# An adaLN, auto-correlation and mixture-of-LoRA kernel: the transpose of h moves from behind base chunk 5 to behind base chunk 6

## The chip, the cores and the metric

The kernel runs on one core of a Trainium2 chip. The metric is the device time of one execution in microseconds (us), as the median of several runs. Profiles are of one execution each.

## The reference

The input x is 64 samples of 64 channels by 1024 values. Two residual layers follow each other. What they compute, cut to its core:

```
# layer 1: a rank-16 adapter chosen by sample, then auto-correlation
Bx   = einsum('bni,bri->bnr', x, B[attn_id])            # rank 16
z    = einsum('bnr,bor->bno', Bx, A[attn_id])
corr = irfft(rfft(z) * conj(rfft(z)))                   # along the 1024 values
w, delay = top_k(corr, 6);  w = softmax(w)
x    = x + sum_k w[k] * roll(z, -delay[k])
# layer 2: mixing of channels, then a linear layer with 8 rank-16 experts, top 2
x2   = einsum('bct,bcd->bdt', x, mix_w[mix_id])
h    = einsum('nd,erd->ner', x2, A_stack) * combine     # combine: top 2 of softmax(x2 @ W_router.T)
x    = x + x2 @ W_base.T + b_base + 2 * einsum('ner,eor->no', h, B_stack)
```

## The kernel before

**Tiles.** The 4096 rows (64 samples by 64 channels) are cut into 32 tiles of 128 rows. The work is a software pipeline written out by hand, with a stream of instructions for each engine and semaphores between them. Nothing reorders it: each engine does its own stream from the first row to the last, and a wait holds up all that stands behind it there.

**Slots.** `slot(s, u, i)`, for s from 3 to 34, works on several tiles at once: the adapter and the spectrum of tile s, the delays and rolled additions of tile s-1 (`last`), the mixing of tile m = s-2, and the router, the linear layer and the experts of tile t = s-3. u is s modulo 4. The samples' adapter matrices are prepared for a group g of four tiles at a time, a piece in each slot: u = 0 transposes A and folds it on GpSimd (`folds`), u = 1 transposes the folds back (`fold_transposed`, copied by ScalarE in `fold_out`), u = 2 computes the spectrum of A, u = 3 transposes B. Tiles t = 2, 6, 10, 14, 18 and 22 have their linear layer in a slot with u = 1 and such a preparation.

**TensorE in a slot.** `project(t)` computes h and the router's logits into h_ps. Then `base(t, c)` follows for c = 0 to 7, the linear layer in eight chunks of the inner dimension. A chunk is six matmuls of 512 columns: two halves of the output, and three products each, of values split into a high and a low part. The smaller steps of the other tiles stand between the chunks: `x_transposed`, `b_times_x`, `bx_repeated`, `spectrum` (L597, behind chunk 4), `adapter_out` (L604, behind chunk 5), `h_transposed` (L644). Behind chunk 7 come `experts(t)` (six matmuls into o_ps), `mixed(m)` (L628, 16 passes into x_ps) and `correlation(s)` (c_ps).

**The chain of h.** VectorE's `router(t, 1)` multiplies h_ps with the routing weights into `hc` (L1102). `h_transposed` waits for it on TensorE. ScalarE copies the result to `ht_hi` (L927), VectorE subtracts that to get `ht_lo` (L1012), and `experts` waits for `ht_lo`:

```python
def h_transposed(t):
    pe.wait_ge(hc_out, t + 1)
    pe.transpose(ht_ps, hc, ident).then_inc(ht_mm, 1)
def experts(t):
    pe.wait_ge(ht_l, t + 1)
```

**What stands around it.** On ScalarE `ht_hi` stands between the copy of y (L873) and `y_store` (two DMA issues and a sum of squares, L880), then comes `eo_high` (L887), which waits for the powers on GpSimd (L1281 to L1289), and in u = 1 then `fold_out` (L795). On VectorE `ht_lo` stands behind `add_rolled(last, 1)`, ahead of `add_rolled(last, 2)`, `eo_low` and the addition of the output. `mixed(m)` in u = 1 waits for `fold_out`, since both use x_ps.

Of the kernel before, what the change touches and what calls it, by code (L numbers as in the profile page):

```python
# [135 lines left out]
def tiles(nc, v):  # L136
# [6 lines left out]
    with ExitStack() as ctx:  # L143
# [193 lines left out]
        def has_attn(s):  # L337
            return s < NT

        def has(t):  # L340
            return 0 <= t < NT

        def has_group(g):
            return g < NG
# [150 lines left out]
        def _(pe):  # L495
# [15 lines left out]
            def a_transposed(g):  # L511
                pe.wait_ge(a_side, g + 1)
                transposed(x_ps, [a_perm[:, j, :] for j in range(KC)]).then_inc(at_ps, 1)

            def fold_transposed(g):
                pe.wait_ge(f2, 5 * g + 5)
                transposed(x_ps, [fold2[:, j // 2, (j % 2) * P:(j % 2 + 1) * P] for j in range(KC)]
                           ).then_inc(ft_ps, 1)

            def a_spectrum(g, odd):  # L520
                if not odd:
                    pe.wait_ge(ft_out, g + 1)

                def mm(dst, c, at0, width, start=False, stop=False, rows=P):
                    return pe.matmul(dst, ft[0:rows, c, :], dft_m[0:rows, at0:at0 + width], start=start, stop=stop,  # L525
                                     skip_group_check=True)

                ev, od = x_ps[:, 0:512], x_ps[:, 512:1024]
                sines = 2 * NCE

                if not odd:
                    mm(ev[:, 0:NCE], 0, 0, NCE, start=True)
                    mm(ev[:, 0:NCE], 1, NCE, NCE)
                    mm(ev[:, 0:NCE], 4, DCOLS - NCE, NCE, rows=TR)
                    mm(ev[:, Q:2 * Q], 4, sines, Q)
                    mm(ev[:, Q:2 * Q], 5, sines + Q, Q, stop=True)
                    return
                mm(od[:, 0:Q], 2, sines + 2 * Q, Q, start=True)
                mm(od[:, 0:Q], 3, sines + 3 * Q, Q)
                mm(od[:, Q:2 * Q], 6, sines + 4 * Q, Q)  # L540
                mm(od[:, Q:2 * Q], 7, sines + 5 * Q, Q, stop=True).then_inc(sp_ps, 1)
# [20 lines left out]
            def b_transposed(g, src=b_raw, dst=x_ps):  # L562
                pe.wait_ge(b_in, (g + 1) * 16 * GS)
                transposed(dst, [src[:, j * P:(j + 1) * P] for j in range(KC)]).then_inc(bt_ps, 1)


            def x_transposed(s, half):
                rows = row[s % NROW]
                if half == 0:
                    pe.wait_ge(row_in[s % NROW], (s // NROW + 1) * 16)  # L570
                    if s > 0:
                        pe.wait_ge(y_free, s)
                for c in range(4 * half, 4 * half + 4):
                    last = pe.transpose(t_ps[:, c * P:(c + 1) * P], rows[:, c * P:(c + 1) * P], ident)  # L574
                last.then_inc(xt_ps, 1)

            def b_times_x(s, u, i):
                if u == 0:
                    pe.wait_ge(bt_out, i + 1)
                for c in range(KC):  # L580
                    if c % 4 == 0:
                        pe.wait_ge(xt_out, 2 * s + 1 + c // 4)
                    q = c % BG
                    last = pe.matmul(bx_ps[q * TR:(q + 1) * TR, :], bt[:, c, u * TR:(u + 1) * TR], xt[:, c, :],
                                     start=c < BG, stop=c >= KC - BG)
                last.then_inc(bx_mm, 1)

            def bx_repeated(s):
                pe.wait_ge(bx_out, s + 1)
                pe.matmul(s_ps, repeat, bx, start=True, stop=True).then_inc(s_mm, 1)  # L590

            def spectrum(s, u, i):
                pe.wait_ge(adapter_in[u % 2], adapter_loads(u, i))
                pe.wait_ge(s_lo, s + 1)
                pe.wait_ge(xt_out, 2 * s + 2)
                for c in range(KC):
                    last = pe.matmul(t_ps[:, c * P:(c + 1) * P], adapter[u % 2][:, L + c * P:L + (c + 1) * P],  # L597
                                     s_t[:, :], start=True, stop=True)
                last.then_inc(spec_mm, 1)

            def adapter_out(s, u):
                pe.wait_ge(sq_out, s + 1)
                for h in range(2):
                    last = pe.matmul(t_ps[:, h * 512:(h + 1) * 512], s_t[:, :],  # L604
                                     adapter[u % 2][:, h * 512:(h + 1) * 512], start=True, stop=True)
                last.then_inc(y_mm, 1)
# [26 lines left out]
            def project(t):  # L633
                if t > 0:
                    pe.wait_ge(ht_l, t)
                for c in range(KC):
                    if c % 4 == 0:
                        pe.wait_ge(x2_f, 2 * t + 1 + c // 4)
                    last = pe.matmul(h_ps[:, 0:HW], x2[:, c, :], aw[:, c, :], start=c == 0, stop=c == KC - 1)  # L639
                last.then_inc(h_mm, 1)  # L640
# [5 lines that stand above are left out]
            def base(t, c):  # L646
                if c % 4 == 0:
                    pe.wait_ge(x2_l, 2 * t + 1 + c // 4)
                if c == 0 and t > 0:
                    pe.wait_ge(out_add, t)  # L650
                for h in range(2):
                    cols = slice(h * 512, (h + 1) * 512)
                    three(o_ps[:, cols], [((x2_hi[:, c, :], x2_lo[:, c, :]),
                                           (wt_hi[:, c, cols], wt_lo[:, c, cols]))], c == 0, False)
# [30 lines left out]
            def slot(s, u, i):  # L685
                t, m, g = s - LAG, s - LAG + 1, i + 1
                attn, ffn, prep = has_attn(s), has(t), has_group(g)
                if ffn:
                    project(t)
                for c in range(KC):  # L690
                    if ffn:
                        base(t, c)
                    if c == 0 and attn:
                        x_transposed(s, 0)
                        x_transposed(s, 1)
                    if c == 2 and attn:
                        b_times_x(s, u, i)
                    if c == 2 and u in (0, 2) and prep and ffn:
                        pe.wait_ge(x2_l, 2 * t + 2)
                    if c == 2 and u == 0 and prep:  # L700
                        a_transposed(g)
                    if c == 3 and attn:
                        bx_repeated(s)
                    if c == 3 and u == 2 and prep:
                        a_spectrum(g, False)
                    if c == 4 and attn:
                        spectrum(s, u, i)
                    if c == 4 and u == 2 and prep:
                        a_spectrum(g, True)
                    if c == 4 and u == 3 and prep:  # L710
                        b_transposed(g)
                    if c == 6 and u == 1 and prep:
                        fold_transposed(g)
                    if c == 5 and attn:
                        adapter_out(s, u)
                    if c == 5 and ffn:
                        h_transposed(t)
                if ffn:
                    experts(t)
                if has(m):  # L720
                    if prep and u == 0:
                        pe.wait_ge(at_out, 2 * g + 2)
                    if prep and u == 1:
                        pe.wait_ge(ft_out, g + 1)
                    if prep and u == 2:
                        pe.wait_ge(g_h, 2 * g + 2)
                        pe.wait_ge(g_lo_sp, g + 1)
                    if prep and u == 3:
                        pe.wait_ge(bt_out, g + 1)
                    mixed(m)  # L730
                if attn:
                    correlation(s)
# [54 lines left out]
            correlation(2)  # L787
            pe.wait_ge(w_l, 16)
            slots(slot, FILL)


# [545 lines left out]
```

## Time and profile before

| | before |
|---|---|
| median of 3 runs | 863.77 us (860.15 to 866.63) |
| the profiled execution | 866.46 us |
| its span, from the first to the last instruction | 864.6 us |
| its mean granted TensorE clock | 0.968 of full speed |
| TensorE matmul busy | 91% of the span |
| VectorE busy | 76% |
| GpSimd busy | 58% |
| ScalarE busy | 38% |

The first 104 us or so fill the pipeline and prepare the weights. From there to about 818 us the slots follow each other with a pattern that repeats every four, and the last three tiles of the linear layer run alone to the end. Times in the trace are in us from the span's start. Matmuls overlap: their start-to-start distance is shorter than their duration.

### The profile page before, as it was taken

The numbers are of one execution on the slowest core, as the hardware profiler recorded it, in microseconds if no ns is written. First come the engines' busy times: TensorE is split into PE (matmuls) and PEld (weight loads), VectorE is DVE, ScalarE is ACT, GpSimd is POOL, SyncE is SP. The second block draws the span as 40 slices with busy tenths as digits, with TensorE's granted clock in tenths as the row PEclk, the third lists the DMA queues.
The fourth block names the chain that finished last, engine by engine and source line by source line (L and its number), as shares of the span: only waits on it lengthen the run. The fifth ranks groups of instructions, "written<-read, shape, count | busy, mean of one in ns | idle before, by whom it ended". The sixth has DMA issues, their size and how long they took to land.

```text
span 864.6 us, 14435 instructions
## 1 busy us (share of the span) xinstructions
PE 787.2 (91%) x4828; PEld 655.8 (76%) x4828; DVE 660.5 (76%) x1387; ACT 330.4 (38%) x624; POOL 503.7 (58%) x447
## 2 busy tenths in 40 slices
PE   2957799899998999999998999899998999999897
PEld 2745677688787887788877888688777887877686
DVE  1266798878888787878788787878788788888852
ACT  3454444333434344233434344333433432333211
POOL 0123467846575667846675766846566664566521
PEclk9776899999999999999999999999999999999999
DMA  7769587768976787778877787778877677875621
GB/s 215 219 183 248 200 257 232 241 220 242 273 230 220 230 247 237 249 227 242 249 241 237 226 245 248 245 225 250 225 221 246 212 236 234 256 239 185 195 74 49
DMA packets 65661, 193.48 MB, mean 224 GB/s; under 512 B 13548, under 2 KB 23180, under 8 KB 62484
## 3 DMA queue, kind: packets, MB, share of 16 engines
q0 software_dynamic: 23040, 83.90, 32.3%
q1 hardware_dynamic: 31988, 72.93, 29.6%
q10 hardware_dynamic: 10560, 35.75, 10.6%
q8 instruction: 38, 0.62, 0.3%
q14 instruction: 35, 0.29, 0.1%
HBM read 117.82 MB, written 50.33 MB: 194 GB/s over the span
## 4 chain that ended last, share of the span: by engine, by line
PE 49%; POOL 18%; DVE 12%; issue 5%; ACT 4%; DMA 3%; ACTq 0%; POOLq 0%; DVEq 0%
PE o_ps L501 25%; POOL turn L1285 5%; PE h_ps L639 5%; PE x_ps L525 4%; PE c_ps L501 4%; PE x_ps L628 3%; POOL rolled L1262 3%; POOL eo L1288 3%; POOL eo L1289 3%; POOL row L1246 2%; DMA rolled<-y_d,off 2%; DVE row L1071 2%; PE t_ps L597 2%; PE t_ps L574 2%; ACT eo_hi L887 2%
## 5 line engine op out<-in xcount | busy, mean ns | idle before, releaser
L1262 POOL DMA_INDIRECT rolled<-y_d,off x160 | 197.8, 1236 | 240.6 <-DVE mirror L1039 108.2
L1071 DVE SCALAR_TENSOR_TENSOR row<-rolled,weight,row 128x1024 f32<-128x1024 f32 x160 | 220.8, 1380 | 14.1 <-DMA rolled<-y_d,off 8.2
L501 PE MATMUL o_ps<-wt_hi,x_hi 128*128 128x512 f32 x512 | 220.8, 431 | 0.0
L501 PE MATMUL o_ps<-wt_hi,x_lo 128*128 128x512 f32 x512 | 204.1, 399 | 0.0
L501 PE MATMUL o_ps<-wt_lo,x_hi 128*128 128x512 f32 x512 | 203.7, 398 | 0.0
L501 PEld LDWEIGHTS o_ps<-wt_hi,x_hi 128*128 128x128 f32 x512 | 98.1, 192 | 22.2 <-issue 5.0
L501 PEld LDWEIGHTS o_ps<-wt_hi,x_lo 128*128 128x128 f32 x512 | 96.9, 189 | 23.5
L501 PEld LDWEIGHTS o_ps<-wt_lo,x_hi 128*128 128x128 f32 x512 | 97.6, 191 | 15.6
L1246 POOL TENSOR_TENSOR row<-row,bias 128x1024 f32<-128x1024 f32 x32 | 78.7, 2459 | 17.6 <-PE x_ps L628 17.0
L848 ACT ACTIVATE turn<-t_ps 128x512 f32<-128x512 f32 x64 | 34.9, 595 | 126.4 <-PE t_ps L574 126.4
L1285 POOL TENSOR_TENSOR turn<-turn 128x256 f32<-128x256 f32 x64 | 72.1, 1146 | 2.6
L628 PEld LDWEIGHTS x_ps<-mix,row 128*128 128x128 f32 x512 | 61.5, 192 | 14.2 <-ACT r L795 12.0
L628 PE MATMUL x_ps<-mix,row 128*128 128x128 f32 x512 | 62.9, 276 | 9.4 <-ACT r L795 9.4
L639 PE MATMUL h_ps<-aw,turn 128*128 128x136 f32 x512 | 65.7, 282 | 0.0
L639 PEld LDWEIGHTS h_ps<-aw,turn 128*128 128x128 f32 x512 | 62.9, 193 | 0.1
L1012 DVE TENSOR_TENSOR eo_lo<-eo,eo_hi 128x640 fp32r<-128x640 f32 x32 | 26.4, 824 | 46.0 <-ACT eo_hi L887 46.0
L1281 POOL TENSOR_TENSOR eo<-turn 1x128 f32<-1x128 f32 x32 | 15.8, 493 | 77.9 <-ACT turn L866 77.9
L866 ACT ACTIVATE turn<-t_ps 128x1024 f32<-128x1024 f32 x32 | 32.8, 1025 | 65.0 <-PE t_ps L597 61.6
L1012 DVE TENSOR_TENSOR x_lo<-x_ps,x_hi 128x512 fp32r<-128x512 f32 x64 | 42.8, 686 | 19.4 <-ACT x_hi L895 19.2
L1096 DVE TENSOR_SCALAR rp<-rex,rinv 128x2 f32<-128x2 f32 x32 | 54.3, 1697 | 1.1
L1063 DVE SCALAR_TENSOR_TENSOR row<-y,weight,row 128x1024 f32<-128x1024 f32 x32 | 50.3, 1571 | 1.1
L501 PE MATMUL c_ps<-back_hi,eo_hi 128*128 128x256 f32 x128 | 39.7, 310 | 11.6 <-DVE eo_lo L1012 11.6
(156 smaller groups left out, 1459.7 us busy)
## 6 DMA issues: line engine op xcount, KB each, us to landing
y_d<-y ACTq DMA_DIRECT2D x64, 512.0 KB, 3.6
row<-in_x SPq DMA_DIRECT2D x32, 512.0 KB, 7.5
out<-row SPq DMA_DIRECT2D x32, 512.0 KB, 6.0
adapter<-g_hi SPq DMA_DIRECT2D x62, 256.0 KB
adapter<-g_lo SPq DMA_DIRECT2D x31, 256.0 KB
r<-in_L_cond_A SPq DMA_DIRECT2D x60, 64.0 KB, 3.9
r<-in_L_cond_B SPq DMA_DIRECT2D x56, 64.0 KB
rolled<-y_d,off POOLq DMA_INDIRECT x160
```

Of the source, the lines that this page charges most:

```text
L501: last = pe.matmul(dst, a, b, start=start and n == 0, stop=stop and n == len(todo) - 1)
L525: return pe.matmul(dst, ft[0:rows, c, :], dft_m[0:rows, at0:at0 + width], start=start, stop=stop, skip_group_check=True)
L628: last = pe.matmul(x_ps[:, c * P:(c + 1) * P], row[t % NROW][:, c * P:(c + 1) * P], mix[t % NMIX][:, :], start=True, stop=True)
L639: last = pe.matmul(h_ps[:, 0:HW], x2[:, c, :], aw[:, c, :], start=c == 0, stop=c == KC - 1)
L848: act.activation(xt[:, 4 * h:4 * h + 4, :].rearrange("p k c -> p (k c)"), t_ps[:, h * 512:(h + 1) * 512], ACT.Copy).then_inc(xt_out, 1)
L1012: return dve.tensor_tensor(dst, src, hi.bitcast(F32), ALU.subtract)
L1063: dve.scalar_tensor_tensor(rows[:, :], y[:, :], weight[:, 5:6], rows[:, :], ALU.mult, ALU.add).then_inc(sum_step, 1)
L1071: dve.scalar_tensor_tensor(rows[:, :], from_buffer[:, :], weight[:, n:n + 1], rows[:, :], ALU.mult, ALU.add).then_inc(sum_step, 1)
L1096: step(dve.tensor_scalar(rp[:, :], rex[:, :], rinv[:, :], LORA_SCALE, ALU.mult, ALU.mult))
L1246: pool.tensor_tensor(rows[:, :], rows[:, :], bias[:, :], ALU.add).then_inc(biased, 1)
L1262: pool.indirect_dma_start(out=rolled[at % RB][:, :], out_offset=None, in_=y2_d[u], in_offset=bass.IndirectOffsetOnAxis(ap=off[s % 2][:, n: ...
L1285: step(pool.tensor_tensor(pw[a], pw[a], sq[:, a, 1, :, :].rearrange("p h r -> p (h r)"), ALU.add), a == 1)
```

## The change

The call of `h_transposed` moves from behind chunk 5 to behind chunk 6. No instruction is added or removed, and only TensorE's stream changes.

```diff
                     if c == 6 and u == 1 and prep:
                         fold_transposed(g)
                     if c == 5 and attn:
                         adapter_out(s, u)
-                    if c == 5 and ffn:
+                    if c == 6 and ffn:
                         h_transposed(t)
```

The first place is TensorE in a slot with u = 1 and a preparation. x_hi and x_lo are the split rows of the tile, wt the weights; L507 is `fold_transposed`, whose `const` is the identity. Before:

```order
L604 MATMUL t_ps<-adapter,s_t 128x512 [waits sq_out]
L604 MATMUL t_ps<-adapter,s_t 128x512
L644 MATMUL h_ps<-const,hc 128x128 [waits hc_out]
L501 MATMUL o_ps<-wt_hi,x_hi 128x512
L501 MATMUL o_ps<-wt_lo,x_hi 128x512
L501 MATMUL o_ps<-wt_hi,x_lo 128x512
L501 MATMUL o_ps<-wt_hi,x_hi 128x512
L501 MATMUL o_ps<-wt_lo,x_hi 128x512
L501 MATMUL o_ps<-wt_hi,x_lo 128x512
L507 MATMUL x_ps<-const,r 128x128 [waits f2]
L507 MATMUL x_ps<-const,r 128x128 x7
```

The same stretch now:

```order
L604 MATMUL t_ps<-adapter,s_t 128x512 [waits sq_out]
L604 MATMUL t_ps<-adapter,s_t 128x512
L501 MATMUL o_ps<-wt_hi,x_hi 128x512
L501 MATMUL o_ps<-wt_lo,x_hi 128x512
L501 MATMUL o_ps<-wt_hi,x_lo 128x512
L501 MATMUL o_ps<-wt_hi,x_hi 128x512
L501 MATMUL o_ps<-wt_lo,x_hi 128x512
L501 MATMUL o_ps<-wt_hi,x_lo 128x512
L507 MATMUL x_ps<-const,r 128x128 [waits f2]
L507 MATMUL x_ps<-const,r 128x128 x7
L644 MATMUL h_ps<-const,hc 128x128 [waits hc_out]
```

The transpose of h and its wait have moved behind the six matmuls of chunk 6 and behind the eight transposes of the folds.

The second place is TensorE in a slot without `fold_transposed`, from the transpose of h to the first matmul of `experts` (bs_hi, ht_hi), now:

```order
L644 MATMUL h_ps<-const,hc 128x128 [waits hc_out]
L501 MATMUL o_ps<-wt_hi,x_hi 128x512
L501 MATMUL o_ps<-wt_lo,x_hi 128x512
L501 MATMUL o_ps<-wt_hi,x_lo 128x512
L501 MATMUL o_ps<-wt_hi,x_hi 128x512
L501 MATMUL o_ps<-wt_lo,x_hi 128x512
L501 MATMUL o_ps<-wt_hi,x_lo 128x512
L501 MATMUL o_ps<-bs_hi,ht_hi 128x512 [waits ht_l]
```

Six matmuls, chunk 7, now stand between the transpose and the experts, where there were twelve.

## Rows read from the trace of the kernel before

**Rows 1.** The page: engines' busy time, and the chain that ended last, by engine.

```profile
PE 787.2 (91%) x4828; PEld 655.8 (76%) x4828; DVE 660.5 (76%) x1387; ACT 330.4 (38%) x624; POOL 503.7 (58%) x447
PE 49%; POOL 18%; DVE 12%; issue 5%; ACT 4%; DMA 3%; ACTq 0%; POOLq 0%; DVEq 0%
```

**Rows 2.** Chain that ended last, 258 to 276 us: start, duration, what.

```profile
267.50 1.69 POOL eo L1289
269.21 0.74 ACT eo_hi L887
269.95 0.92 ACT r L795
```

**Rows 3.** Waits of PE, 104 to 860 us: total us, times, longest us.

```profile
PE h_ps L644 <- DVE hc L1102: 11.8, 10, 3.1
PE x_ps L628 <- ACT r L795: 9.4, 6, 1.6
PE t_ps L597 <- issue: 6.5, 8, 2.4
PE o_ps L501 <- DVE ht_lo L1012: 0.4, 1, 0.4
```

**Rows 4.** Timeline of tile 6's slot (u = 1): start, duration, what [idle before].

```profile
262.12 0.63 PE L604 MATMUL t_ps<-adapter,s_t 96*128 96x512 f32 x2
263.58 0.29 DVE L1102 TENSOR_TENSOR hc<-h_ps,combine 128x128 f32<-128x128 f32 x1
263.93 0.33 PE L644 MATMUL h_ps<-const,hc 128*128 128x128 f32 x1 [1.17 <-DVE hc L1102]
...
266.82 0.28 DVE L1012 TENSOR_TENSOR ht_lo<-h_ps,ht_hi 128x128 fp32r<-128x128 f32 x1
267.78 0.40 PE L501 MATMUL o_ps<-bs_hi,ht_hi 128*128 128x512 f32 x1
...
270.91 0.38 PE L628 MATMUL x_ps<-mix,row 128*128 128x128 f32 x1 [1.56 <-ACT r L795]
```

**Rows 5.** Stretches: length, busy time by engine, granted PE clock, DMA share, GB/s.

```profile
core 0: us, PE busy (x) PEld busy (x) DVE busy (x) ACT busy (x) POOL busy (x), PEclk, DMA share, GB/s
271.00:274.40 3.40, 3.40 (x30) 3.40 (x31) 1.82 (x3) 2.07 (x4) 0.62 (x1) 1.00 0.92 248
629.80:633.20 3.40, 3.40 (x10) 2.62 (x9) 2.62 (x3) 1.18 (x2) 2.30 (x3) 0.50 0.45 181
728.80:732.20 3.40, 3.40 (x10) 2.60 (x9) 2.37 (x2) 1.38 (x2) 2.56 (x4) 0.50 0.14 55
820.90:824.30 3.40, 2.75 (x7) 2.27 (x8) 3.23 (x7) 0.28 (x1) 0.87 (x1) 0.51 0.00 0
```

**Rows 6.** Timeline, spectrum's first matmul and experts' first, three slots with u = 0.

```profile
431.67 1.08 PE L597 MATMUL t_ps<-s_t,adapter 96*128 96x128 f32 x8
...
437.40 0.40 PE L501 MATMUL o_ps<-bs_hi,ht_hi 128*128 128x512 f32 x1
...
628.54 1.08 PE L597 MATMUL t_ps<-s_t,adapter 96*128 96x128 f32 x8 [2.44 <-issue]
...
635.85 0.40 PE L501 MATMUL o_ps<-bs_hi,ht_hi 128*128 128x512 f32 x1
...
727.28 1.08 PE L597 MATMUL t_ps<-s_t,adapter 96*128 96x128 f32 x8 [1.97 <-issue]
```

**Rows 7.** Timeline of tile 29's slot, near the end.

```profile
821.54 0.47 PE L644 MATMUL h_ps<-const,hc 128*128 128x128 f32 x1 [3.07 <-DVE hc L1102]
...
823.99 0.28 DVE L1012 TENSOR_TENSOR ht_lo<-h_ps,ht_hi 128x128 fp32r<-128x128 f32 x1
...
825.77 0.40 PE L501 MATMUL o_ps<-bs_hi,ht_hi 128*128 128x512 f32 x1
```

**Rows 8.** Chain that ended last, tile 30's chunks 6, 7 and experts.

```profile
839.61 4.20 PE o_ps L501 x18
```

**Rows 9.** Timeline of tile 30's slot: transpose of h, and ht_lo.

```profile
839.33 0.27 PE L644 MATMUL h_ps<-const,hc 128*128 128x128 f32 x1
...
839.95 0.29 DVE L1012 TENSOR_TENSOR ht_lo<-h_ps,ht_hi 128x128 fp32r<-128x128 f32 x1 [4.14 <-ACT ht_hi L927]
```

## The prediction

> **What bounds the kernel now.** I read the page first. TensorE is busy for 91% of the span and holds 49% of the chain that ended last, GpSimd 18% [rows 1]. So TensorE sets the pace for most of the time and hands it to GpSimd now and then. To see where, I followed the chain through a slot with u = 1. There it runs over GpSimd's powers, the copy eo_hi and fold_out on ScalarE (L795), and comes back to TensorE at mixed, which starts at 270.91 [rows 2, 4]. From mixed on, through the slots u = 2 and u = 3 up to the spectrum in u = 0, TensorE hardly waits, and what it waits for there comes from itself. From that spectrum on, GpSimd's powers and folds carry the chain to the next mixed of u = 1. This is a loop of four slots, and it goes round six times.
>
> Then I read TensorE's waits from 104 us on. It waited 11.8 us at the transpose of h for hc, 10 times; 9.4 us at mixed for fold_out, 6 times; 6.5 us at the spectrum for a DMA (named "issue", since the profile shows no releaser there), 8 times; and 0.4 us at experts for ht_lo, once [rows 3]. The change can take away only the first. The slots that matter are the six with u = 1, where both of the first two waits stand in one slot, and tile 29 near the end, with the longest wait, 3.07 us [rows 4, 7].
>
> Last I read the granted clock in stretches that follow TensorE's pauses. Behind the pause of 2.44 us that ended at 628.54, the one of 1.97 us that ended at 727.28, and within the one of 3.07 us that ended at 821.54, the clock was at 0.50 or 0.51, which is the 1.2 GHz level. Behind the pause of 1.56 us at mixed it stayed at 1.00, the 2.4 GHz level [rows 4 to 7]. All six pauses at mixed are alike (9.4 us in 6 waits, the longest 1.6), and none was followed by the lower level.
>
> **The change part by part. Chunk 6 goes ahead of the transpose, u = 1.** Six base matmuls take a third of 4.20 us, 1.40 us [rows 8]. In tile 6's slot adapter_out starts at 262.12, and its two matmuls go at 0.233 us apart, so TensorE is free at 262.59; the wait of before ends at 263.93 [rows 4]. That is 1.34 us of waiting (1.17 by the trace's own count, which lets a matmul last longer than its slot in the pipeline). After the change chunk 6 and the fold transposes fill it, and the stream behind comes 1.34 us sooner. hc is then ready long before it is asked for, so this wait is gone in all six slots.
>
> **What is late next.** ht_lo is on VectorE behind an addition of a rolled row and starts at 266.82 whether the transpose is early or late, since the new transpose is at about 264.8 and the copy to ht_hi right behind it. It ends at 267.10. TensorE would reach experts at 267.78 - 1.34 = 266.44, and waits there to 267.15, 0.7 us. Experts then end 267.78 - 267.15 = 0.63 us sooner than before. Mixed doesn't start sooner: fold_out ends at 270.87, behind eo_hi and the powers on GpSimd, none of which depends on the transpose [rows 2, 4]. So the 0.63 us goes to the pause in front of mixed. It was 1.56 us and becomes 1.56 + 0.63 = 2.19 us. The direct gain is zero, six times.
>
> **What the longer pause does.** 2.19 us lies between 1.97 and 2.44 us, which both were followed by the lower clock, and above 1.56, which never was. I take it that the clock falls here too. The price comes from a slot with u = 0: from the spectrum's first matmul to the first of experts it is 437.40 - 431.67 = 5.73 us at the full clock, and 635.85 - 628.54 = 7.31 us with the fall in it, so 1.58 us for one fall [rows 6]. It would hit mixed, the correlation and the next projection, just where TensorE takes the pace over again, so nothing hides it. The bounds for the six: 0 if no fall comes, and 6 x 1.58 = 9.5 us if all come. An estimate by stretches: at half speed for 3.4 us [rows 5] TensorE loses up to 1.7 us, so 10.2 us as the outer bound. I take all six, at 1.58: +9.5 us.
>
> **The Trainium skill on such a pause.** TensorE: Matmul & The Clock Gate, section "Why this matters for your kernels", warns only of pauses between bursts of matmuls that are longer than this one. By that rule the six falls don't come, and the sum is without the 9.5 us; the first rival is this case. The pauses of 1.97 and 2.44 us in this trace speak against it.
>
> **The tail, tile 29.** hc comes at 821.5 because VectorE is late, and TensorE waits 3.07 us. After the change chunk 6 runs inside this wait. The transpose stays at 821.54, and ht_lo stays where it is, at 823.99 to 824.27, behind VectorE's additions. Chunk 7 takes 1.4 us at the full clock and at most 2.8 at half (twice that), so it ends by 824.4 either way. Experts start at 824.35 in place of 825.77, which is 1.42 us sooner [rows 7]. From here to the end TensorE alone sets the pace (chunks 6 and 7 and the experts of tile 30 are one unbroken piece [rows 8]), so -1.4 us. The bound on the other side: the two pauses that are left (1.7 us ahead of the transpose, 1.1 ahead of experts) could bring the clock down a little later, at 1.58 us, which makes +0.2 us.
>
> **The other slots.** In the remaining 25 slots hc is early or GpSimd has the pace, and the transpose just comes 1.40 us later (in tiles 0, 21, 25, 27 and 28 a short wait shrinks besides). The cover of experts shrinks from 12 matmuls to 6. From the transpose to the end of ht_lo it takes 839.95 + 0.29 - 839.33 = 0.91 us where both engines are free [rows 9], against 0.13 us of its own and 1.40 us of chunk 7: 0.6 us are to spare. Where VectorE or ScalarE is behind, it is so before and after alike. I cost this at nothing; what hides it is chunk 7, and the price if that cover is gone is the second rival. The copy of ht_hi also holds up y_store and eo_high on ScalarE, by 0.4 to 0.8 us; the store of y is wanted only in the next slot, and eo_high waits for GpSimd in most slots.
>
> **The sum.** +9.5 - 1.4 = +8.1 us. On the profiled execution that is 866.46 + 8.1 = 874.6 us, of which the span is 864.6 + 8.1. That execution lies 2.7 us above the median, and it holds two DMA pauses of some 2 us with a fall of the clock each, which other runs may not have. On the median it is 863.77 + 8.1 = 871.9 us, 0.9% slower.
>
> **Rival 1: the clock stays up, not slower.** The pause of 2.19 us isn't enough to bring the clock down. For it: none of the six pauses of 1.56 us did, and each fall in the trace had a longer stop or other short ones beside it. Against it: 1.97 us was enough. Then only the tail is left: 863.77 - 1.4 = 862.4 us. It decides at the pause ahead of mixed, for which this trace has neighbours on both sides, 1.56 us without a fall and 1.97 us with one.
>
> **Rival 2: the cover is too short.** If, from the transpose to ht_lo, ScalarE's copy of y or an addition on VectorE comes in between and it takes over 1.5 us instead of 0.91, experts wait in ordinary slots too. With half a us in 20 slots, that is 10 us on top of my forecast or 10 us alone: 872 us without the falls, 882 with them. For it: experts waited for ht_lo only once with 12 matmuls of cover, so nothing shows how close it was. Against it: the copy of y ends before the new place of the transpose, and VectorE's additions end early enough in the slots I looked at.
>
> **Rival 3: some of the falls.** Whether the clock falls may depend on chance in where the pause lies. Two to four falls give 863.77 + 3.2 to 6.3 - 1.4 = 865.5 to 868.7 us.
>
> **How the numbers follow.** All or nearly all falls (five or six): 0.58, at 870.3 to 871.9, with 871.9 as the forecast. Rival 1: 0.18. Rival 3: 0.16. Rival 2: 0.06. That leaves 0.02 for a gain with a cause that I don't see. Runs of before lie from 860.2 to 866.6, so a median is good to some 2.5 us, and two medians tell no difference under about 1%, which is 8.6 us. The limits are 855.1 and 872.4 us. The main case lies just under the upper limit, with 0.42 of its chance above it: 0.24. With rival 2 (0.05) slower is 0.29, faster 0.02, the same 0.69. The range reaches down to 861.0, which takes in most of rival 1, and up to 876.5: 863.77 + 10.2 + 0.2 = 874.2 for the outer bounds, and the spread of a median above it.
>
> **What would show it.** Right: in the changed profile the wait of L644 for hc is gone in the six slots; experts wait for ht_lo by 0.7 us there; the pause ahead of mixed reads about 2.2 us; the granted clock behind it is 0.50, with mixed and the correlation at half speed; tile 29's experts start 2.8 us behind its transpose where it was 4.2. Wrong: pauses of 2.2 us with the clock at 1.00 behind them, or waits of experts for ht_lo in slots other than u = 1. What would upset all of it is a change in how often the spectrum waits for its DMA, worth some 4 us each time with its fall of the clock.

## The result, and the profile after

| | before | after |
|---|---|---|
| median | 861.96 us (858.92 to 866.63, 4 runs) | 870.92 us (867.86 to 876.42, 4 runs) |
| profiled execution | 866.46 us | 867.86 us |
| its span | 864.6 us | 866.1 us |

The ratio is 1.0087, with a 95% interval from 1.0048 to 1.0126: the kernel became 0.9% slower, some 7.5 us. It isn't the quotient of the two medians, which lie 9.0 us apart, so the loss is known only as 7.5 to 9 us. Ratios leave out slow executions, those over 1.5% above the fastest of the same kernel; the only one here, of 864.85 us, is in the last experiment. The two profiled executions differ by 1.4 us only, since the one of before is the slowest of its four and the one of after the fastest. So I read places in them, not their ends.

The profile's page of the changed kernel, in the two lines that stood in [rows 1]: engines' busy time, and the chain by engine.

```profile
PE 789.9 (91%) x4828; PEld 659.6 (76%) x4828; DVE 654.6 (76%) x1387; ACT 332.3 (38%) x624; POOL 508.4 (59%) x447
...
PE 47%; POOL 19%; DVE 13%; issue 5%; ACT 4%; DMA 2%; ACTq 0%; POOLq 0%; DVEq 0%
```

Nothing shows here. A change of 0.9% that sits in six places doesn't move the shares. TensorE's waits from 104 to 860 us (total us, times, longest us), to be read against [rows 3], say more:

```profile
PE x_ps L628 <- ACT r L795: 12.4, 6, 2.1
PE o_ps L501 <- DVE ht_lo L1012: 9.0, 12, 1.0
PE c_ps L501 <- DVE eo_lo L1012: 8.2, 16, 1.0
PE t_ps L597 <- issue: 2.6, 5, 2.0
PE h_ps L644 <- DVE hc L1102: 1.3, 1, 1.3
```

The wait at the transpose fell from 11.8 to 1.3 us, and what is left of it is tile 29's. The 10.5 us came back as 3.0 us more at mixed (9.4 before) and 8.6 us more at experts (0.4 before). Of the twelve waits at experts, six stand in the six slots (0.62 to 0.67 us each), one is tile 29's (1.03 us), and five are elsewhere: tiles 0 and 20 (0.64 and 0.44 us) and tiles 26 to 28 (0.99 us each). These five are what rival 2 looked for, and the experiments below weigh them. The wait for a DMA at the spectrum was 3.9 us shorter in this execution; over the profiles of this document it lies anywhere from 2.5 to 7.7 us. The timeline of tile 6's slot, against [rows 4], shows the exchange:

```profile
262.42 0.63 PE L604 MATMUL t_ps<-adapter,s_t 96*128 96x512 f32 x2
...
265.16 0.27 PE L644 MATMUL h_ps<-const,hc 128*128 128x128 f32 x1
265.47 0.28 ACT L927 ACTIVATE ht_hi<-h_ps 128x128 fp32r<-128x128 f32 x1 [1.36 <-PE h_ps L644]
...
267.14 0.28 DVE L1012 TENSOR_TENSOR ht_lo<-h_ps,ht_hi 128x128 fp32r<-128x128 f32 x1
267.47 0.50 PE L501 MATMUL o_ps<-bs_hi,ht_hi 128*128 128x512 f32 x1 [0.62 <-DVE ht_lo L1012]
267.81 0.39 PE L501 MATMUL o_ps<-bs_lo,ht_hi 128*128 128x512 f32 x1
...
270.14 1.01 ACT L795 ACTIVATE r<-x_ps 128x1024 f32<-128x1024 f32 x1
...
271.20 2.56 PE L628 MATMUL x_ps<-mix,row 128*128 128x128 f32 x16 [2.06 <-ACT r L795]
...
276.31 2.01 PE L639 MATMUL h_ps<-aw,turn 128*128 128x136 f32 x16
```

The transpose no longer waits. ht_lo comes 4.72 us behind adapter_out's start, where it came 4.70 us behind it before, and mixed 8.78 us behind it, where it was 8.79. So what the slot gains at the transpose it waits away at experts (0.62 us) and at mixed (2.06 instead of 1.56 us). What is new is the time from mixed to the next projection: 276.31 - 271.20 = 5.11 us. Before, this took 3.54 to 3.56 us in each of the six slots, with the clock at full. The granted clock goes with it. Below is one stretch from each of the six slots (window, length, busy time by engine with the number of instructions, then PEclk, DMA share, GB/s). Where the clock fell, the stretch begins once it had: in tile 6's slot at 272.60, 1.4 us after the pause had ended.

```profile
173.60:177.00 3.40, 3.40 (x18) 3.40 (x18) 1.02 (x3) 2.17 (x4) 0.00 (x0) 0.50 1.00 295
272.60:276.00 3.40, 3.40 (x18) 3.40 (x18) 1.38 (x2) 1.97 (x4) 0.00 (x0) 0.50 1.03 294
370.00:373.40 3.40, 3.38 (x29) 3.38 (x30) 1.82 (x3) 2.07 (x4) 0.72 (x1) 1.00 0.94 248
467.20:470.50 3.30, 3.30 (x18) 3.30 (x17) 1.30 (x2) 1.09 (x2) 0.39 (x1) 0.50 0.88 283
566.20:569.50 3.30, 3.30 (x17) 3.30 (x17) 1.21 (x2) 1.45 (x3) 0.19 (x1) 0.50 0.93 294
665.20:668.50 3.30, 3.30 (x18) 3.30 (x17) 1.24 (x2) 1.37 (x3) 0.23 (x1) 0.50 0.88 271
```

In five of six the clock is at the 1.2 GHz level, and TensorE, busy all the time, gets through 17 or 18 matmuls where the slot at full clock, tile 10's, gets through 29. Before, it got through 29 or 30 in each of the six.

The tail, against [rows 7]:

```profile
824.29 0.33 PE L644 MATMUL h_ps<-const,hc 128*128 128x128 f32 x1 [1.27 <-DVE hc L1102]
826.74 0.28 DVE L1012 TENSOR_TENSOR ht_lo<-h_ps,ht_hi 128x128 fp32r<-128x128 f32 x1
827.07 0.50 PE L501 MATMUL o_ps<-bs_hi,ht_hi 128*128 128x512 f32 x1 [1.03 <-DVE ht_lo L1012]
```

Experts start 2.78 us behind the transpose, where it was 4.23 us: 1.45 us won. By these rows most of it is the clock here too. Before, chunk 6 stood behind the pause of 3.07 us, and its six matmuls took 2.70 us in place of 1.40:

```profile
821.67 0.78 PE L501 MATMUL o_ps<-wt_hi,x_hi 128*128 128x512 f32 x1
...
824.37 0.40 PE L501 MATMUL o_ps<-wt_hi,x_hi 128*128 128x512 f32 x1
```

Without these 1.30 us experts would have come 4.23 - 1.30 = 2.93 us behind the transpose before as well, an estimate that leaves 0.15 us to the cover by chunk 6. In the changed kernel the pauses of 1.27 and 1.03 us brought no fall, and chunk 7 ran at 0.23 us a matmul.

### The profile page after: what moved, and what is told of

Read it like the earlier page. It is cut to its first block, busy times and chain, and to the rows that moved or that the text cites. A ratio compares the mean times of both kernels' runs of the same rounds, so it can differ in the third digit from the quotient of the medians.

```text
span 866.1 us, 14435 instructions
## 1 busy us (share of the span) xinstructions
PE 789.9 (91%) x4828; PEld 659.6 (76%) x4828; DVE 654.6 (76%) x1387; ACT 332.3 (38%) x624; POOL 508.4 (59%) x447
## 3 DMA queue, kind: packets, MB, share of 16 engines
q10 hardware_dynamic: 10560, 35.75, 10.5%
## 4 chain that ended last, share of the span: by engine, by line
PE 47%; POOL 19%; DVE 13%; issue 5%; ACT 4%; DMA 2%; ACTq 0%; POOLq 0%; DVEq 0%
PE o_ps L501 23%; POOL turn L1285 5%; PE h_ps L639 4%; PE x_ps L525 4%; PE x_ps L628 4%; PE c_ps L501 4%; POOL rolled L1262 3%; POOL eo L1288 3%; POOL eo L1289 3%; POOL row L1246 3%; DVE row L1071 3%; ACT eo_hi L887 2%; PE t_ps L574 2%; PE t_ps L597 2%; DVE row L1176 2%
## 5 line engine op out<-in xcount | busy, mean ns | idle before, releaser
L1262 POOL DMA_INDIRECT rolled<-y_d,off x160 | 201.3, 1258 | 240.7 <-DVE mirror L1039 113.0
L628 PEld LDWEIGHTS x_ps<-mix,row 128*128 128x128 f32 x512 | 67.6, 208 | 17.2 <-ACT r L795 15.0
L628 PE MATMUL x_ps<-mix,row 128*128 128x128 f32 x512 | 69.4, 294 | 12.4 <-ACT r L795 12.4
L1285 POOL TENSOR_TENSOR turn<-turn 128x256 f32<-128x256 f32 x64 | 69.0, 1098 | 2.6
L1096 DVE TENSOR_SCALAR rp<-rex,rinv 128x2 f32<-128x2 f32 x32 | 51.6, 1613 | 1.1
L893 ACT ACTIVATE turn<-x_ps 128x512 f32<-128x512 f32 x64 | 38.1, 595 | 28.1 <-PE x_ps L628 28.1
```

The source lines that it names most:

```text
L628: last = pe.matmul(x_ps[:, c * P:(c + 1) * P], row[t % NROW][:, c * P:(c + 1) * P], mix[t % NMIX][:, :], start=True, stop=True)
L893: act.activation(x2[:, 4 * h:4 * h + 4, :].rearrange("p k r -> p (k r)"), x_ps[:, h * 512:(h + 1) * 512], ACT.Copy).then_inc(x2_f, 1)
L1096: step(dve.tensor_scalar(rp[:, :], rex[:, :], rinv[:, :], LORA_SCALE, ALU.mult, ALU.mult))
L1262: pool.indirect_dma_start(out=rolled[at % RB][:, :], out_offset=None, in_=y2_d[u], in_offset=bass.IndirectOffsetOnAxis(ap=off[s % 2][:, n: ...
L1285: step(pool.tensor_tensor(pw[a], pw[a], sq[:, a, 1, :, :].rearrange("p h r -> p (h r)"), ALU.add), a == 1)
```

## The experiments

Each ratio is to runs of the kernel before on the same chip, with a 95% interval. "Clock theory" in the expectations says that the longer pause at mixed brings the clock down, "cover theory" that experts lack matmuls in front of them while ht_lo is made. A fall is read in two ways: by the granted clock behind mixed, and by the time from mixed to the next projection, which in the six slots of every kernel with fold_out in its old place was either 3.52 to 3.56 us or 5.11 to 5.17 us, and never between.

**One part alone: only the six slots.**

```diff
-                    if c == 6 and ffn:
+                    if c == (6 if u == 1 and prep else 5) and ffn:
                         h_transposed(t)
```

> The transpose of h stands behind chunk 6 only in the six slots with u = 1 and a preparation, behind chunk 5 everywhere else. Clock theory (the pause ahead of mixed grows from 1.56 to about 2.06 us and the clock falls to 1.2 GHz behind it): pause of 2.06 us and about five falls stay, the gain in the tail is gone, so 861.96 + 8.96 + 1.4 = about 872 us. Cover theory (the 25 ordinary slots pay for a chunk less between the transpose and experts): 862 us, same as before.

Measured: 873.1 us (869.92 to 877.84) against 864.47, ratio 1.0102 (1.0067 to 1.0137). The whole loss is in these six slots. Three of the stretches behind mixed, in the same columns; the other three are alike:

```profile
173.10:176.40 3.30, 3.30 (x17) 3.30 (x17) 1.22 (x2) 1.43 (x3) 0.21 (x1) 0.50 0.87 276
...
371.10:374.40 3.30, 3.30 (x18) 3.30 (x17) 1.05 (x2) 1.74 (x4) 0.04 (x1) 0.50 0.96 314
...
671.50:674.80 3.30, 3.30 (x17) 3.30 (x17) 1.17 (x2) 1.48 (x3) 0.16 (x1) 0.50 0.92 291
```

Here the clock fell six times of six, and each time the next projection came 5.14 to 5.17 us behind mixed.

**The other part alone: everywhere but in the six slots.**

```diff
-                    if c == 6 and ffn:
+                    if c == (5 if u == 1 and prep else 6) and ffn:
                         h_transposed(t)
```

> The opposite part: behind chunk 6 everywhere but in the six slots with u = 1 and a preparation, which keep it behind chunk 5. Clock theory: pauses at mixed are 1.56 us again with no fall behind them, the tail gains 1.4 us, so about 860.6 us. Cover theory: the whole loss is here, about 870 us.

Measured: 861.18 us (857.34 to 867.51) against 864.47, ratio 0.9964 (0.9941 to 0.9988). That is 3 us less, with the expected 1.4 us inside the interval. TensorE's waits in it:

```profile
PE x_ps L628 <- ACT r L795: 9.4, 6, 1.6
...
PE o_ps L501 <- DVE ht_lo L1012: 2.0, 3, 1.0
```

The pauses at mixed are those of before. With six matmuls of cover in 26 slots, experts waited three times, 2.0 us in all: in tiles 0 and 9 (0.65 and 0.35 us), and in tile 29 (1.03 us), where the sooner start of 1.45 us is net of it. The changed kernel's waits in tiles 20 and 26 to 28 aren't there, so which slots have such waits differs from one profiled execution to the next. The cover theory falls as an account of the loss.

**The pause filled with work.** The changed kernel, with transposes whose result nobody reads:

```diff
                     if prep and u == 1:
+                        for _ in range(8):
+                            pe.transpose(h_ps[:, 384:384 + P], ident, ident)
                         pe.wait_ge(ft_out, g + 1)
```

> The changed kernel with eight transposes more in the six slots with u = 1 and a preparation, of the identity into unused columns of h_ps, issued ahead of the wait for fold_out at mixed (0.8 us of TensorE inside the pause; their output is not used). Clock theory: the pause reads about 1.2 us, no fall behind it, and more work on TensorE makes the kernel faster: about 860.6 us. Cover theory, or any theory by which the transpose's place alone costs: about 871 us or a little more.

Measured: 862.96 us (858.89 to 866.6) against 864.47, ratio 0.9982 (0.9958 to 1.0005). The expected 860.6 us was set against a kernel before of 861.96, so it means 0.9984. 48 needless transposes take the loss away. The wait at mixed reads 1.2 us at most in each of the six slots (L797 is fold_out's copy, which the edit moved down by two lines), and the next projection came 3.54 to 3.56 us behind mixed, so no fall:

```profile
PE x_ps L628 <- ACT r L797: 7.2, 6, 1.2
```

Experts still waited 11 times for ht_lo here, 7.8 us in all, without a loss: the second ground on which the cover theory falls.

**Filled with less.** The same with three transposes.

```diff
-                        for _ in range(8):
+                        for _ in range(3):
```

> The changed kernel with three transposes more ahead of the wait for fold_out in the six slots, where the earlier run had eight (their output is not used). The pause should read about 1.75 us, between 1.56 us (no fall in any slot) and 1.97 us (a fall). Clock theory gives one of two times, nothing between except by a count of falls: 0.998 without falls, 1.008 with five. Any theory in which only the length of the waits counts gives the time of the changed kernel in both fill runs.

Measured: 863.33 us (859.65 to 864.65) against 863.15, ratio 0.9994 (0.9977 to 1.0011). The waits at mixed are 1.75 us each, and the clock was at full behind all six. The first two and the last of these stretches:

```profile
PE x_ps L628 <- ACT r L797: 10.5, 6, 1.7
...
173.20:176.50 3.30, 3.30 (x29) 3.30 (x30) 1.72 (x3) 2.07 (x4) 0.63 (x1) 1.00 0.93 251
270.20:273.50 3.30, 3.30 (x29) 3.30 (x30) 1.73 (x3) 2.07 (x4) 0.65 (x1) 1.00 0.91 230
...
661.50:664.90 3.40, 3.39 (x29) 3.39 (x30) 1.82 (x3) 2.07 (x4) 0.71 (x1) 1.00 0.92 240
```

It ties with the eight, as the intervals overlap. So shortening the pause from 2.06 to 1.75 us takes 0.9% off the time, and shortening it further, to 1.2 us, takes off nothing one can measure. In neither does mixed start sooner, so this is no sum of waits; what changes in the first step and not in the second is the clock behind the pause. The new pause of 0.63 to 0.66 us at experts, just ahead of the one at mixed, stayed in the six slots in both, so it alone doesn't bring the falls.

**A longer pause without the change.** The kernel before, with the transpose where it was and three tiny copies ahead of fold_out, into a tile of their own (`spare`, 48 columns). The lines below move by one to five.

```diff
             def fold_out(g):
                 act.wait_ge(ft_ps, g + 1)
+                if g > 1:
+                    for k in range(3):
+                        copy(spare[:, 16 * k:16 * k + 16], ident[:, 0:16])
                 copy(r2[:, 0:L], x_ps[:, :]).then_inc(ft_out, 1)
```

> The kernel before, transposes where they were, with three tiny copies more on ScalarE ahead of fold_out in the six slots (into a tile of their own that nobody reads), about 0.5 us in all, so that the pause ahead of mixed reads about 2.05 us. Clock theory: the falls come without the change, so 6 x 0.5 for the delay and 6 x 1.6 for the falls, ratio about 1.013 to 1.015. If a longer pause doesn't bring the clock down by itself, only the delay counts: 3 us, ratio 1.0035.

Measured: 874.14 us (871.94 to 876.53) against 863.15, ratio 1.0123 (1.0098 to 1.0148). The copies took less than I thought: the pause is 1.9 us, 0.34 us longer than before, which is 2 us in all. The ratio means 10.6 us, and the medians differ by 11.0. The wait at mixed, and the stretches behind it:

```profile
PE x_ps L629 <- ACT r L796: 11.4, 6, 1.9
...
173.20:176.50 3.30, 3.30 (x18) 3.30 (x17) 0.81 (x2) 1.60 (x4) 0.00 (x0) 0.50 0.99 293
371.20:374.50 3.30, 3.30 (x17) 3.30 (x17) 0.69 (x1) 1.91 (x4) 0.00 (x0) 0.50 0.97 315
569.20:572.40 3.20, 3.20 (x17) 3.20 (x17) 0.69 (x1) 2.00 (x4) 0.00 (x0) 0.50 0.97 298
668.10:671.40 3.30, 3.30 (x17) 3.30 (x17) 0.84 (x2) 1.08 (x2) 0.26 (x1) 0.50 0.91 282
272.40:275.80 3.40, 3.40 (x30) 3.40 (x31) 1.51 (x3) 2.06 (x4) 0.37 (x1) 1.00 0.86 259
470.20:473.60 3.40, 3.38 (x29) 3.38 (x30) 1.51 (x3) 2.07 (x4) 0.41 (x1) 1.00 0.85 247
```

Four falls of six in this execution. The delay of 2 us and four to six falls of 1.55 us make 8 to 11 us. A longer pause is enough without the change; how many falls the other executions had isn't known.

**What holds mixed back.** In u = 1 mixed waits for fold_out, which stands behind eo_high on ScalarE. Its input is ready long before. The changed kernel with the two exchanged:

```diff
                 if attn:
                     y_store(s, u)
-                    eo_high(s)
                 if prep and u == 1:
                     fold_out(g)
+                if attn:
+                    eo_high(s)
```

> The changed kernel with fold_out ahead of eo_high on ScalarE, so that mixed in u = 1 no longer waits behind GpSimd's powers. If the order on ScalarE is what turned the time won at the transpose into a longer pause, mixed follows the experts at once, the correlation then waits for eo_lo (about 271 in tile 6's slot instead of 272.7), no fall comes, and each of the six slots is 1.8 us shorter: 861.96 - 1.4 - 10.6 = about 850 us. If GpSimd sets the end of these slots in any case, 860.6 us. If the loss is elsewhere, about 870 us.

Measured: 851.25 us (849.11 to 853.94) against 864.47, ratio 0.9851 (0.9821 to 0.9881). The same slot in it:

```profile
262.59 0.27 PE L644 MATMUL h_ps<-const,hc 128*128 128x128 f32 x1
...
264.87 1.01 ACT L795 ACTIVATE r<-x_ps 128x1024 f32<-128x1024 f32 x1
264.90 0.50 PE L501 MATMUL o_ps<-bs_hi,ht_hi 128*128 128x512 f32 x1 [0.65 <-DVE ht_lo L1013]
...
266.41 1.95 PE L628 MATMUL x_ps<-mix,row 128*128 128x128 f32 x16
...
268.68 0.36 PE L501 MATMUL c_ps<-back_hi,eo_hi 128*128 128x256 f32 x1 [0.32 <-DVE eo_lo L1013]
```

fold_out (L795) starts 2.28 us behind the transpose, where it was 270.14 - 265.16 = 4.98 us in the changed kernel, and runs beside the experts. Mixed follows the experts with no wait, and the pause of 2.06 us has become 0.32 us, ahead of the correlation, for eo_lo. The order on ScalarE was what turned time won into time waited.

**The same order on the kernel before**, with the transpose behind chunk 5 everywhere:

> The kernel before (transpose behind chunk 5 everywhere) with fold_out ahead of eo_high on ScalarE. If the order on ScalarE alone held the time back, mixed in u = 1 follows the experts at 269.2 and the correlation starts at about 271 as eo_lo allows: 1.7 us less six times, ratio 0.988, and the change adds only its 1.4 us in the tail. If the wait of 1.34 us at the transpose is worth something once the order is mended, this kernel is clearly slower than the run with both (0.985): up to 0.994.

Measured: 854.33 us (851.93 to 856.96) against 863.15, ratio 0.9894 (0.9871 to 0.9917).

**And with the transpose behind chunk 5 in the six slots alone:**

> Transpose behind chunk 6 everywhere but in the six slots, and fold_out ahead of eo_high. Clock theory with eo_lo as what is late next: the correlation in the six slots starts when eo_lo is ready, wherever the transpose stands, so the same as the run with both, ratio 0.985. If the place of the transpose counts in the six slots, 0.99 or more.

Measured: 852.97 us (849.07 to 857.75) against 863.15, ratio 0.9887 (0.9853 to 0.9922). The order on ScalarE is worth 1.1% by itself. The second kernel was expected at 0.985 and misses that. The run with chunk 6 everywhere (0.9851) was on another chip, so whether the place of the transpose adds more than the tail takes all three kernels on one chip.

> The same kernel as the run with fold_out early on the changed kernel (0.985), beside the next two on one chip. Theory: in the six slots the correlation waits for eo_lo wherever the transpose stands, so the place of the transpose is worth the 1.4 us of the tail and no more: ratio 0.9865, 1.4 us under the next kernel. If the earlier gap of 0.4% to the kernel with the transpose behind chunk 5 is real, it comes again as 3 to 4 us, and something else is won.

> The kernel before with fold_out early, again. Theory: ratio 0.988 to 0.9885, 1.4 us over the kernel with the transpose behind chunk 6.

> Fold_out early, transpose behind chunk 5 in the six slots and chunk 6 elsewhere, again. Theory: the tail's gain is in it and the six slots are the same, so level with the first kernel of this call within 1 us.

Measured, against 863.74: chunk 6 everywhere 851.6 us, ratio 0.987 (0.9844 to 0.9897); chunk 5 everywhere 856.98 us, 0.993 (0.9905 to 0.9955); chunk 5 in the six slots alone 856.16 us, 0.9905 (0.9868 to 0.9943). The gap between chunk 6 and chunk 5 everywhere is 0.43% the first time and 0.60% the second, 4 to 5 us, and the tail accounts for 1.4 us of it. The kernel with chunk 5 in the six slots alone lies 0.35% above chunk 6 everywhere both times. Its interval in the last run reaches the ratios of both neighbours, and its executions spread over 14 us. So the theory that the place in the six slots doesn't matter once the order is mended is not borne out.

The traces show a part of what it missed. It had the correlation wait for eo_lo wherever the transpose stands. But with the transpose behind chunk 5, tile 6's slot has one wait, 1.17 or 1.18 us at the transpose, and none at experts or at the correlation; behind chunk 6 it has 0.65 us at experts and 0.32 us at the correlation, 0.2 us less. From tile 3's experts to tile 23's, five rounds of the loop, the profiled executions took 477.6 and 476.5 us with chunk 6 in these slots, and 478.9, 478.7 and 478.6 us with chunk 5, so about 0.3 us a round. (The last run's took 485.4 us, with a pause of 2.8 us at the spectrum and a fall behind it, and is left out.) Over six slots and with the tail that makes some 3 us. These are five executions, and what the rest of the 4 to 5 us is stays open. The best kernel here is chunk 6 everywhere with fold_out early, 1.3 to 1.5% faster than before.

## Why the prediction was right

**The forecast** was 871.9 us, 8.1 us over the kernel before; measured were 870.92 us and 7.5 us by the ratio, 9.0 us by the medians. That the time itself is met to 1 us is in part luck, since a fourth execution brought the median of before down from 863.77 to 861.96 us.

**The wait at the transpose** went in the six slots, as forecast, with no direct gain. I had mixed at the same place in the slot, and it is, to 0.01 us behind adapter_out's start in tile 6's slot.

**Experts** wait 0.62 us in tile 6's slot; forecast were 0.7 us. The other slots were costed at nothing, and their five waits of 4.1 us in all are a sign of being wrong that the prediction had named. They didn't move the time: the slots of tiles 27 and 28, with a wait of 0.99 us each, are 23.0 us long from experts to experts, where they were 23.7 and 23.0 us before. One reading of the trace was wrong there. TensorE's waits for hc outside the six slots and tile 29 stood in tiles 0, 27 and 28, and in tiles 21 and 25 hc was done over 2 us before the transpose.

**The pause ahead of mixed** is 2.06 us, not 2.19. Experts' first matmul behind its wait is followed by the next after 0.34 us (267.47 to 267.81) where others take 0.233. That is 0.11 us of the difference, which I had left out.

**The fall of the clock** came in five of six slots in the profile, where I took six; it was the step with the most room, since the pause lay between one that never did it and two that did. To take all six was a choice; with five the forecast would have been 870.3 us. That the falls are the cause is shown from three sides: the six slots alone carry the loss, a pause shortened by added work takes it away, and a longer pause makes it without the change.

**The price** of a fall was set at 1.58 us from slots with u = 0. Directly behind mixed it is 1.55 us: 5.11 us from mixed to the next projection, where tile 10's slot of the same execution, without a fall, has 373.58 - 370.02 = 3.56 us. The timeline of tile 10's slot in the changed kernel, in the rows that the difference is taken from:

```profile
370.02 2.05 PE L628 MATMUL x_ps<-mix,row 128*128 128x128 f32 x16 [2.06 <-ACT r L795]
...
373.58 2.02 PE L639 MATMUL h_ps<-aw,turn 128*128 128x136 f32 x16
```

Over the five slots the time is 5.11 to 5.17 us, so 1.55 to 1.61 us a fall. At 1.55 us, five falls make 7.8 us, six 9.3 us.

**The tail** gave 1.45 us; forecast were 1.42, by the same path: experts start as soon as ht_lo is there. What it didn't see is what the gain is made of: chunk 6 inside the wait shortens the pause, and by the estimate above 1.30 us of the 1.45 are the fall of the clock that no longer comes. The pause ahead of the transpose was 1.27 us and not 1.7, and no fall followed. **The sum** is then 7.8 to 9.3, less 1.45: 6.3 to 7.9 us, against 7.5 by the ratio and 9.0 by the medians. It can't be checked to better than this, since single runs of either kernel spread over 8 us, and pauses for a DMA at the spectrum come and go between them.

**The rivals.** Rival 1, by which the clock stays up, is out. The Trainium skill (TensorE: Matmul & The Clock Gate, section "Why this matters for your kernels") warns of longer pauses only, and the five falls behind 2.06 us speak against taking that as a safe limit. Rival 2, the short cover, is out as a cause of the loss by the run with everywhere but the six slots and by the run with eight transposes, though some of its waits are there. Rival 3, that chance has a part in the falls, holds in a small way: five of six here, six of six and four of six in two experiments.

## What to carry to other kernels

Before a wait on the busiest engine is removed, look for the next wait of the same engine behind it. If another engine sets when that one ends, the time only moves there, and it can turn a harmless pause (here 1.56 us) into one that brings TensorE's clock down (2.06 us). Then ask what stands ahead of the releaser in its own queue: here a copy whose input was ready stood behind one that wasn't, and exchanging the two was worth 1.1%, more than the transpose's place by itself. Where a pause can't be removed, needless matmuls in it can be cheaper than the slow stretch behind it: three transposes in each of six slots took the loss of 0.9% away.

## What was not expected of the hardware

The length of a pause alone doesn't settle whether the clock falls. Pauses of 1.9 us were followed by a fall in four of six slots, and those of 1.75 us in none of six; yet in the run with three fillers a pause of 2.81 us at the spectrum was followed by the full clock:

```profile
628.12 1.08 PE L597 MATMUL t_ps<-s_t,adapter 96*128 96x128 f32 x8 [2.81 <-issue]
...
628.20:631.50 3.30, 3.30 (x19) 2.84 (x20) 3.06 (x8) 1.37 (x2) 1.02 (x3) 1.00 0.52 206
631.50:634.80 3.30, 3.30 (x17) 2.62 (x16) 2.15 (x3) 2.11 (x4) 3.22 (x3) 1.00 0.40 164
```

The same place before, with a pause of 2.44 us, had its fall [rows 5]. And at tile 25's spectrum the pause of 1.97 us before had a fall behind it [rows 5, 6], while one of 1.98 us in the changed kernel, which ended at 730.95, had none:

```profile
731.00:734.40 3.40, 3.40 (x19) 2.94 (x20) 3.16 (x8) 1.44 (x2) 1.09 (x3) 1.00 0.47 186
```

What else decides it isn't shown here. A kernel with such pauses can have falls in some executions and slots and not in others, which may be a part of its spread from run to run. That share isn't measured here.
